# The up product's scaling in a quantised Hadamard feed-forward moves from VectorE to ScalarE

**Profiler page.** One profiled execution on the slowest core, in us unless ns is written; L12 is line 12 of the kernel. 1 busy time (PEld: TensorE's weight loads), 2 busy tenths in 40 slices (PEclk: granted clock), 3 DMA queues, 4 the chain that ended last, 5 costly groups with the idle time before them and its releaser, 6 DMA issues. The chain is left out here.

```text
span 3317.4 us, 54068 instructions
## 1 busy us (share of the span) xinstructions
PE 2834.3 (85%) x20468; PEld 1995.4 (60%) x20468; DVE 2096.6 (63%) x3763; ACT 1114.1 (34%) x2348; POOL 452.7 (14%) x516
## 2 busy tenths in 40 slices
PE   7999999999975799967799999996668888846998
PEld 4666566566553777754455555554567777726664
DVE  5544544644528667644366776667478888946774
ACT  3333333343332223222245444444233223201222
POOL 0110111011012100000012122122122222200000
PEclk9999999999997899977899999998788888867999
DMA  6100100110015554371423333332600000026441
GB/s 233 44 32 12 43 32 12 43 39 36 6 40 172 159 141 136 99 229 41 144 98 131 131 122 103 119 107 76 189 19 23 18 18 18 24 88 191 167 141 49
DMA packets 103179, 292.17 MB, mean 88 GB/s; under 512 B 33481, under 2 KB 56681, under 8 KB 93457
## 3 DMA queue, kind: packets, MB, share of 16 engines
q1 hardware_dynamic: 75408, 220.09, 19.8%
q0 software_dynamic: 18704, 53.14, 5.4%
q10 hardware_dynamic: 8848, 16.10, 1.9%
HBM read 246.24 MB, written 43.04 MB: 87 GB/s over the span
## 5 line engine op out<-in xcount | busy, mean ns | idle before, releaser
L2074 PE MATMUL bank<-ffn_qT,ffn_wgu 128*128 128x112 bf16 x4096 | 245.9, 231 | 55.5 <-DVE ffn_gs L2257 46.1
L2074 PEld LDWEIGHTS bank<-ffn_qT,ffn_wgu 128*128 128x128 fp8e4 x4096 | 241.7, 109 | 61.8 <-issue 59.3
L1462 DVE TENSOR_REDUCE latent_nmax<-bank 112x1 f32<-112x487 f32 x128 | 85.2, 665 | 269.1 <-PE bank L1327 261.3
L1828 POOL TENSOR_SCALAR grouped_probs<-grouped_probs,grouped_rsum 112x375 f32<-112x375 f32 x256 | 149.4, 603 | 766.7 <-DVE grouped_rsum L1882 766.7
L1878 DVE TENSOR_REDUCE grouped_nmax<-bank 112x1 f32<-112x375 f32 x256 | 122.4, 541 | 129.5 <-PE bank L1705 127.7
L2204 POOL TENSOR_TENSOR ffn_h<-ffn_sl,ffn_us 128x448 f32<-128x448 f32 x64 | 138.9, 2171 | 405.4 <-ACTq L2159 219.1
L1288 PEld LDWEIGHTS bank<-latent_hT,latent_wq 128*128 128x128 f32 x1536 | 180.3, 195 | 9.5 <-issue 9.1
L1288 PE MATMUL bank<-latent_hT,latent_wq 128*128 128x112 f32 x1536 | 179.5, 278 | 0.0
L1251 POOL TENSOR_SCALAR latent_probs<-latent_probs,latent_rsum 112x487 f32<-112x487 f32 x128 | 88.0, 687 | 659.7 <-DVE latent_rsum L1467 659.7
L2158 ACT ACTIVATE ffn_sl<-ffn_gs,ffn_sgu 128x112 f32<-128x112 f32 x256 | 78.3, 376 | 290.9 <-DVEq L2259 290.8
L1792 ACT ACTIVATE grouped_probs<-bank,grouped_nmax 112x375 f32<-112x375 f32 x256 | 143.3, 572 | 91.1 <-DVE grouped_nmax L1878 91.1
(11 more groups left out here) (397 smaller groups left out, 5776.3 us busy)
## 6 DMA issues: line engine op xcount, KB each, us to landing
grouped_raw<-L_weights SPq DMA_DIRECT2D x24, 2048.0 KB, 8.1
points_spread<-numbers SPq DMA_DIRECT2D x32, 912.0 KB
codes<-grouped_code SPq DMA_DIRECT2D x24, 512.0 KB, 7.2
latent_hT<-ctxT SPq DMA_DIRECT2D x8, 1500.0 KB, 6.9
plain_ctxT<-ctxT POOLq DMA_DIRECT2D x8, 1500.0 KB, 17.8
plain_ctx<-ctx POOLq DMA_DIRECT2D x8, 1500.0 KB, 35.1
grouped_ctxT<-ctxT SPq DMA_DIRECT2D x8, 1500.0 KB, 8.0
latent_xy<-planes SPq DMA_DIRECT2D x8, 1024.0 KB, 8.5
```

Source lines behind the costliest of these rows:

```text
L1828: pool.tensor_scalar(pr[:, g % 2, j, :], pr[:, g % 2, j, :], rsum[:, g % 2, j:j + 1], 1.0, ALU.mult, ALU.mult)\
L2074: mm = pe.matmul(ahead.tile(t)[:, i * Q:(i + 1) * Q], wgu[:, u0 + f // 4, c:c + P], qT[:, k, :], start=(k == 0), stop=(k == KC - 1))
```

**Old kernel.**

| what | value |
|---|---|
| time, median of 3 | 3325.47 us (3320.1 to 3327.86) |
| the profiled execution | 3318.99 us, span 3317.4 us |
| mean granted TensorE clock | 0.923 |
| busy in the span | PE 2834.3, DVE 2096.6, ACT 1114.1, POOL 452.7 us |
| one batch in mid stage, 2690.80 to 2758.70 us | PE 57.28, DVE 59.55, ACT 21.92, POOL 16.98 us of 67.90; granted clock 0.88 |
| 2826.60 to 2894.50 us, the last batch with steps woven in | PE 59.99, DVE 60.92, ACT 18.39, POOL 19.78 us of 67.90; granted clock 0.90 |
| scaling of up, VectorE L2264, between 2440 and 2880 us | x216, 57.3 us, mean 327 ns |
| PE L2074, gate and up, same stretch | 208.1 us busy; idle before it 51.7 us, of which 44.4 us until DVE ffn_gs L2257 |
| ScalarE table loads for root and Silu, same stretch | x6 and x6, 1283 ns each |

**Computes.**

```python
def quantize_act(x):
    scale = jnp.maximum(jnp.max(jnp.abs(x), axis=-1, keepdims=True) / QMAX, 1e-08)
    return jnp.clip(jnp.round(x / scale), -8.0, 7.0) * scale
...
had_scale = 1.0 / math.sqrt(INTER)          # INTER = 4096, QMAX = 7.0
xq = quantize_act(x)
wq = quantize_weight(w_gate_up)
gate_up = jnp.einsum('bsh,oh->bso', xq, wq)
gate, up = (gate_up[..., :INTER], gate_up[..., INTER:])
h = jax.nn.silu(gate) * up
h = matmul_hadU(h, had_scale)
hq = quantize_act(h)
wdq = quantize_weight(w_down)
out = jnp.einsum('bsi,oi->bso', hq, wdq)
```

**Patch.** VectorE's four instructions per step that scaled up by weight scale times token scale are gone. ScalarE reads the up bank behind its Silu of the same step and applies the weight's scale alone. The token's scale is put in at the row maximum of the transformed batch, where one small VectorE instruction on 112 x 1 values is added; `sx` gets two slots for that. The gate product keeps the token's scale.

```diff
@@ hadamard_ffn @@
-        sx, rsx, rsh, sh = (*(s_.sb(n, [Q, 1]) for n in ("sx", "rsx", "rsh")), s_.sb("sh", [Q, 2]))
+        rsx, rsh, sx, sh = (*(s_.sb(n, [Q, 1]) for n in ("rsx", "rsh")), *(s_.sb(n, [Q, 2]) for n in ("sx", "sh")))
...
@@ block.scalar @@
                 if not isinstance(b, int) or b > 0:
 
-                    act.wait_ge(us_ready, b * STEPS)
+                    act.wait_ge(gs_ready, b * STEPS)
                 act.activation(sxb[:], ahead.tile("sx")[:, 0:Q], ACT.Copy).then_inc(ahead.free("sx"), 1)
...
                         act.activation(sl[:, j % 2, i, :], gs[:, j % 2, i, :], ACT.Silu, scale=sgu[:, f // 4, f % 4:f % 4 + 1])
                     act.drain().then_inc(sl_ready, 1)
+                    t = ("u", j)
+                    act.wait_ge(ahead.full(t), ahead.count(t, b))
+                    act.sem_inc(passed, 1)
+                    for i in range(G):
+                        f = G * j + i
+                        op = act.activation(us[:, j % 2, i, :], ahead.tile(t)[:, i * Q:(i + 1) * Q], ACT.Copy,
+                                            scale=sgu[:, 8 + f // 4, f % 4:f % 4 + 1])
+                    op.then_inc(ahead.free(t), 1)
+                    act.drain().then_inc(us_ready, 1)
...
@@ block.vector @@
-            def reduced(src, scale, rscale, unit):
+            def reduced(src, scale, rscale, unit=None):
 
                 dve.tensor_reduce(scale, src, AX, ALU.max, apply_absolute_value=True)
                 dve.drain()
                 divide(dve, scale, rscale, 7.0)
-                dve.tensor_scalar(scale, scale, unit, 1e-8, ALU.mult, ALU.max)
+                if unit is not None:
+                    dve.tensor_scalar(scale, scale, 2.0 ** -6, unit, ALU.mult, ALU.mult)
+                    dve.drain()
+                dve.tensor_scalar(scale, scale, 1e-8, None, ALU.max)
                 dve.drain()
                 dve.reciprocal(rscale, scale)
                 dve.drain()
-                if unit != 1.0:
-                    dve.tensor_scalar(rscale, rscale, unit, None, ALU.mult)
+                if unit is not None:
+                    dve.tensor_scalar(rscale, rscale, 2.0 ** -6, unit, ALU.mult, ALU.mult)
                     dve.drain()
...
                 dve.drain().then_inc(gs_ready, 1)
-                t = ("u", j)
-                dve.wait_ge(ahead.full(t), ahead.count(t, b))
-                for i in range(G):
-                    f = G * j + i
-                    op = dve.scalar_tensor_tensor(out=us[:, j % 2, i, :], in0=ahead.tile(t)[:, i * Q:(i + 1) * Q],
-                                                  scalar=sgu[:, 8 + f // 4, f % 4:f % 4 + 1], in1=sxb[:], op0=ALU.mult, op1=ALU.mult)
-                op.then_inc(ahead.free(t), 1)
-                dve.drain().then_inc(us_ready, 1)
...
-                reduced(hb[:], sh[:, slot:slot + 1], rsh[:], 2.0 ** -6)
+                reduced(hb[:], sh[:, slot:slot + 1], rsh[:], sx[:, slot:slot + 1])
```

More of the change, by code:

```diff
@@ L2045, in _, with entered @@
         def _(pe):
-            def entered(b):
+            def entered(b, slot):
                 t = "xT"
@@ L2057, in entered @@
                 pe.wait_ge(ahead.free(t), ahead.count(t, b))
-                pe.matmul(ahead.tile(t)[:, 0:Q], sx[:].broadcast_to([Q, P]), C.ident[0:Q, 0:Q], start=True, stop=True)\
+                pe.matmul(ahead.tile(t)[:, 0:Q], sx[:, slot:slot + 1].broadcast_to([Q, P]), C.ident[0:Q, 0:Q], start=True, stop=True)\
                   .then_inc(ahead.full(t), 1)
@@ L2076, in gate_and_up @@
                         mm.then_inc(ahead.full(t), 1)
-            entered(0)
+            entered(0, 0)
             gate_and_up(0, lambda j: pe.wait_ge(gu_loaded[j // 2], 32) if j % 2 == 0 else None)
@@ L2122, in sequence @@
                 if gate_up:
-                    entered(b + 1)
+                    entered(b + 1, 1 - slot)
                     gate_and_up(b + 1, lambda j: down(b - 1, j // 3 - 1) if j in (3, 6) and not first else None)
@@ L2238, in statistics, with quantised @@
                 norm.statistics(dve, z[:], 0)
-            def quantised(b):
+            def quantised(b, slot):
                 norm.scale(dve, z[:], z[:], 0, b)
@@ L2245, in quantised @@
                     dve.wait_ge(ahead.full("sx"), ahead.count("sx", b - 1))
-                reduced(z[:], sx[:], rsx[:], 1.0)
+                reduced(z[:], sx[:, slot:slot + 1], rsx[:])
                 integers(q[:], z[:], rsx[:]).then_inc(q_ready, 1)
@@ L2276, in _ @@
             statistics(0)
-            quantised(0)
+            quantised(0, 0)
             dve.wait_ge(sgu_loaded, 16)
@@ L2282, in _ @@
                 step(0, j)
-            quantised(1)
+            quantised(1, 1)
             dve.wait_ge(sdb_ready, 1)
@@ L2328, in sequence @@
                 if quantise:
-                    quantised(b + 2)
+                    quantised(b + 2, slot)
             rounds(dve, sequence)
```

**Forecast.** VectorE was taken to bound step 0 to step 5, ScalarE step 5 to step 0. Six batches saving 30 us, plus 7 for the first, less 3 for prologue and tail, gave about 35 us saved: 3290 us, range 3268 to 3308.

**Effect.** Change in run time: -1.6%.

The new kernel took 3273.46 us (median of 4 runs, 3268.81 to 3277.11) against 3326.66 us of the kernel before (4 runs). The ratio is 0.9842, 95% interval 0.9823 to 0.9861: 53 us less.

A forecast was written before the change was run, and what follows sets the result against it.

The forecast's parts named there:

- VectorE sets the pace between step 0 and step 5: Mid-stage, 41.1 us where VectorE alone decides; five up scalings (6.2 us) and the 1.4 us up-bank wait go.
- ScalarE takes over behind step 5: Step 5 to step 0, 26.5 us: three added ScalarE scalings move its first Hadamard copy out by 2.7 us, giving 29.2.
- Step 0 to step 5 comes to 33.8 us: VectorE's stretch, 41.1 us before, less five up scalings and the up-bank wait, plus a 0.24 us instruction.
- 3.3 us from the first gate products to the first full bank: End of ScalarE's stretch, before step 0: nothing is saved there, so it stays 3.3 us.
- The sum: Six whole batches give 30 us, the first woven batch about 7, prologue and tail return 3: about 35 us saved.
- the prediction's upper figure of 5.2: Upper end of the saving forecast per batch, 4.6 to 5.2 us, with a batch at about 63 us.
- the 3 us laid off for the prologue and the tail: Outside the whole batches: the prologue and the tail were to return 3 us of the saving.
- The best case: If ScalarE's part hides better, up to 8.8 us a batch go and the time nears 3265 us.

**Why the prediction was right in direction and too small.**

The main cause of the measured outcome: VectorE paced each batch from its scaling of gate in step 0 to that of step 5, and this stretch fell from 41.11 to 32.17 us in the batches compared. Five scalings of up and a wait for the up bank are gone from it, and its four butterflies take 18.6 us instead of 22.1, as they no longer wait for GpSimd's product. ScalarE's longer chain, from step 5 to its first Hadamard copy, gave 2.79 us back. In all this batch fell from 67.6 to 60.4 us, and the mean of six from 66.7 to 58.9 us. From step 5 of the first batch to step 5 of the eighth the new kernel saves 54.5 us, where the whole program saves 53.

**VectorE sets the pace between step 0 and step 5: right.** The prediction took off five up scalings with their drains (6.2 us) and the wait for the up bank (1.4 us), and added 0.24 us for the small instruction at the row maximum. When VectorE scaled up again in steps 0 to 4 and ScalarE only in 5 to 7, this stretch went back to 42.15 us in one batch (41.0 us in the mean of six, 40.5 before) and the whole kernel to 3349.69 us, slower than before, although VectorE had less to do than before.

**ScalarE takes over behind step 5: right.** The prediction moved its first Hadamard copy out by 2.7 us; it moved by 2.79 (9.06 to 11.85 us behind step 5). With steps 5 to 7 given back to VectorE the copy lay 9.40 us behind step 5 and the kernel took 3254.11 us, 19 us less than the new kernel; about 10 us of it lie in this layer's batches by the traces, and 7.5 us ahead of them, in code that both share. So the change's last three scalings are a loss, hidden in its net gain.

**Step 0 to step 5 comes to 33.8 us: too long, it was 32.17.** This is the step that missed most. The prediction kept VectorE's four butterflies at their length of before. But they held 3.5 us in which VectorE stood still for GpSimd's product: 22.1 us before, 18.6 after. Before, the product started with a butterfly's first half (2.29 us), was over about 1 us behind its end, and the second half took 3.22 us instead of 2.28. After, up reaches GpSimd later and the butterfly starts sooner, so the product waits in the second half and runs behind it: in two of the four beside the scaling of gate, at a cost of 0.13 us to the next half, in one while VectorE waits for a bank, in one beside the first output instruction. That this is cause and not company was shown in the kernel before: with twelve useless copies behind Silu on ScalarE, which only make the product later, it took 3304.63 us instead of 3326.65; with four such copies, which leave the product in the first half, it took 3331.06 us, ratio 0.9999 (0.9981 to 1.0016). The product's moment is worth some 20 us. In the new kernel the 3.5 us a batch come to about 24 us over seven batches, an estimate from the butterflies' lengths. Against it stands a new wait of 1.49 us for TensorE's gate bank in step 3, which the prediction didn't have either; in the other batches of this trace it is 0 to 1.50 us.

The Trainium skill, page SBUF — State Buffer, section "SBUF: two separate sides", states that VectorE instructions with two SBUF inputs and GpSimd instructions that read SBUF take a shared port pair as an exclusive lock for a whole instruction, whichever starts first. The traces agree: a butterfly half that started first ran its 2.29 us while the product stretched to 3.27 us, and the product then held the next half for 0.94 us; where both were ready at once, the product took its 1.13 us and the first half 3.27. Its section "Who interferes with whom" has an instruction with at most one SBUF input outside this, unless it runs in a mode that takes two ports; here the scaling of gate, one input in PSUM and one in SBUF, kept its 0.62 us beside the product.

**3.3 us from the first gate products to the first full bank: mis-sized, 1.87 us in this batch.** Before, the granted clock was 0.50, the level of 1.2 GHz, in the 3.28 us from the start of these products to the bank; after, it was 1.00, the level of 2.4 GHz, in the 3.2 us from their start, and the low stretch lay on the Hadamard products instead (0.68, 8.17 us for what took 7.29 at 0.77), behind a TensorE gap of 4.46 us. The products ahead of the gate products cost 0.35 us more, the gate products' start 1.41 us less, so this helped by 1.1 us in this batch. It isn't so in all: the first bank took 3.1 to 3.3 us in each of the six batches before, and after it took 1.8 to 1.9 us in three of them and 3.2 to 3.3 in the other three. From the first copy to the next step 0 the mean fell from 17.0 to 16.2 us. Over the six batches the granted clock rose from 0.88 to 0.93, and TensorE's busy time fell from 324.9 to 301.8 us for the same 4003 matmuls. Why the low stretch fell where it did, and how much of the gain the higher clock gave, was not separated by a run.

**The sum.** A batch was put at about 63.0 us and took 60.4, so 4.6 us were promised and 7.2 came (the prediction's upper figure of 5.2 follows from none of its lengths: 67.9 less 63.0 is 4.9). Of the gap of 2.6 us, 3.5 come from the butterflies and 1.4 from the first bank; the wait in step 3 takes 1.5 back, 0.35 go to the products between copy and gate, and the rest, 0.4 to 0.5 us, to smaller pieces. The prediction's batch was also longer than most: it took steady batches to be 67.9 us apart, and their mean was 66.7 before. Of the 3 us laid off for the prologue and the tail, 1.2 us are seen, in the first batch and behind the last. The best case, 8.8 us a batch and 3265 us, had no working; by its own sum it gives 3269. The time, 3273.46 us, fell into the range of 3268 to 3308, near its lower end. It came near the prediction's best case, but not for the reason given there: ScalarE's part did not hide better, the butterflies' gain of some 24 us was in no term of the sum, and no rival named it. That it stayed inside the range, by 5 us, is partly luck.

**What to carry to other kernels.**

When work moves from a busy engine to an idle one, ask of every stretch of the loop which engine ends it: here moving the same scaling from VectorE to ScalarE was a gain in steps 0 to 4 and a loss in steps 5 to 7, and moving it in steps 0 to 4 alone gave 3254.11 us, against 3273.46 with all eight moved. Compare the durations of like instructions in one trace: two halves of one butterfly at 2.29 and 3.22 us told of a neighbour here, and no idle time showed it. Such a wait can be removed without doing less work, by changing when the neighbour starts: twelve useless copies on ScalarE, which made the product later, brought the kernel before from 3326.65 to 3304.63 us.

**What the runs showed of the hardware that was not expected.**

Between two VectorE instructions back to back, with two SBUF inputs each, GpSimd's waiting product got its turn: in the butterflies read here it never broke into a half, but came before the next one. A product of 1.13 us lasted 3.27, 2.22 or 1.25 us by the trace, as it began 0.02, 1.06 or 2.04 us behind the start of the first half, and the second half took 3.22 or 3.23 us each time. Beside the row maximum, with one input from SBUF, product and maximum both kept their lengths, 1.13 and 4.42 us. One tile in SBUF as input is not always enough for that: in the new kernel a product lasted 2.73 us where VectorE scaled `hb` for the rounding, and ended 1.0 us behind that instruction. Why this one held the product up was not tested.

```profile
2648.39 2.35 DVE L2244 TENSOR_SCALAR ffn_hb<-ffn_hb,ffn_rsh 112x4096 f32<-112x4096 f32 x1 [0.21 <-issue]
2649.00 2.73 POOL L2213 TENSOR_TENSOR ffn_h<-ffn_sl,ffn_us 128x448 f32<-128x448 f32 x1 [1.67 <-ACTq L2168]
```
